# Last stage of a four-stage token kernel: early weight loads, an earlier zero fill, a new order of gathers, and scaling on GpSimd

### Which function is being tuned?

```python
# 1  Gram-Schmidt of U and V (128x32), gated response added to x
hidden + strength * (hidden @ basis @ basis.T[:, :R] @ resp_w.T + resp_b + safety_bias)
# 2  layer norm over D and over tokens, per-sample gamma/beta, then top-2 of 8 experts for each token
gates, idx = top_k(softmax(h_flat @ router_w), 2)
y = sum_k gates[k] * (relu(h @ exp_w1[idx[k]] + exp_b1) @ exp_w2[idx[k]] + exp_b2);  x = x + y
# 3  one of 8 experts for each sample (128 -> 512 -> 128), layer norm
h = gelu(x @ Wi[expert] + bi);  r = h @ Wo[expert] + bo + x
y = (r - mean) * rsqrt(var + 1e-12) * gamma[expert] + beta[expert]
# 4  rotation of groups of four channels by theta and phi of the sample
out = [x0*ct + x1*st, -x0*st + x1*ct, x2*cp + x3*sp, -x2*sp + x3*cp]
```

### What does the change do?

The last stage has eight places for its first weights (`W2`) in the stead of four: the first four are loaded by SyncE during blocks 8, 11, 14 and 17 of the token experts, the next four after the last one; ScalarE loads the others, 14 in the stead of 18. The zero fill of the expert rows is issued from SyncE ahead of the wait for x, in the stead of behind the big weight loads. Five lower gathers go ahead, not seven, with rings of six semaphores. GpSimd does `scaled` for pairs 3 to 9, as two `tensor_scalar` and one `tensor_tensor`, into one of two buffers `yb`; VectorE keeps it for pairs 0, 1, 2 and 10. `FINISH` places the pairs anew, with two pairs behind the last block, not three.

```diff
--- before.py
+++ after.py
@@ -40,10 +40,12 @@
 NB2 = (NS + E * (SPT - 1)) // SPT
 LAG = 2
 LEAD = 4
-EARLY = 7
-LOWER_AT = (1, 2, 4, 5, 7, 8, 10, 11, 13)
+EARLY = 5
+LOWER_AT = (1, 2, 3, 5, 6, 7, 8, 9, 10, 12, 13)
+POOL_SCALED = (3, 4, 5, 6, 7, 8, 9)
+WI_AT = (8, 11, 14, 17)
 RING = 4
-FINISH = {6: (0,), 9: (1,), 11: (2,), 13: (3,), 15: (4,), 16: (5,), 18: (6,), 19: (7,), 21: (8, 9, 10)}
+FINISH = {6: (0,), 8: (1,), 10: (2,), 12: (3,), 13: (4,), 15: (5,), 16: (6,), 18: (7,), 20: (8,), 21: (9, 10)}
 SKIP = 2 * NT
 EPS_GS, EPS_LN, EPS_T, EPS_SP, EPS_L2 = 1e-8, 1e-5, 1e-8, 1e-8, 1e-12
 PI = 3.141592653589793
@@ -259,12 +261,16 @@
         yg = big[:, 0:2 * NT].rearrange("p (i k d) -> p i k d", k=2, d=D)
         x2T = big[:, 2 * NT:3 * NT + P]
         hgb = sb("hgb", [P, 2, P])
+        YF = 3 * NT + P
+        W2 = [panels[:, 0:FF], panels[:, FF:2 * FF], big[:, YF + 6 * D:YF + 6 * D + FF], big[:, YF + 6 * D + FF:YF + 6 * D + 2 * FF]] + [
+            ws[:, r, :] for r in range(RING)]
+        NW2 = len(W2)
         gelu0 = sb("gelu0", [P, 2])[:]
         x2 = sb("x2", [P, RING, D])
         st2, mv2 = sb("st2", [P, 6]), sb("mv2", [P, NB2, 2])
         ve2, rs2 = (sb(n, [P, NB2]) for n in ("ve2", "rs2"))
-        YF = 3 * NT + P
-        yb, yc, ysn = (big[:, YF + k * D:YF + (k + 2) * D].rearrange("p (j d) -> p j d", d=D) for k in (0, 2, 4))
+        yb0, yc, ysn = (big[:, YF + k * D:YF + (k + 2) * D].rearrange("p (j d) -> p j d", d=D) for k in (0, 2, 4))
+        yb = [yb0, panels[:, 2 * FF:2 * FF + 2 * D].rearrange("p (j d) -> p j d", d=D)]
         yn = w2[:].rearrange("p e c d -> p (e c d)")[:, 0:NB2 * D].rearrange("p (j d) -> p j d", d=D)
         yo = w1[:].rearrange("p e f -> p (e f)")[:, 0:NB2 * D].rearrange("p (j d) -> p j d", d=D)
 
...
         hg_ready = [sem(f"hg_ready{i}") for i in range(RING)]
         es_stored = [sem(f"es_stored{i}") for i in range(RING)]
         x_ready = [sem(f"x_ready{i}") for i in range(RING)]
-        ylo_ready = [sem(f"ylo_ready{i}") for i in range(RING)]
+        ylo_ready = [sem(f"ylo_ready{i}") for i in range(EARLY + 1)]
         yhi_ready = [sem(f"yhi_ready{i}") for i in range(RING)]
         w1_ready = sem("w1_ready")
         b2_ready = [sem(f"b2_ready{i}") for i in range(RING)]
@@ -374,6 +380,10 @@
                 sp.dma_start(dst, src).then_inc(ld_small, 16)
             for dst, src in ROWS:
                 sp.dma_start(dst, src).then_inc(ld_rows, 16)
+            sp.wait_ge(gs_zero, 1)
+            for b in range(0, NB1, RING):
+                n = min(RING, NB1 - b)
+                sp.dma_start(edram[b * P:(b + n) * P, :].rearrange("(r p) d -> p r d", p=P), es[:, 0:n, :]).then_inc(rows_zero, 16)
             for r in range(RING):
                 sp.wait_ge(x_ready[r], 16 * (TILES // RING))
             sp.dma_start(w2[:], exp_w2.rearrange("e (c p) d -> p e c d", p=P)).then_inc(ld_w2, 16)
@@ -387,9 +397,6 @@
                                  rows[bass.ds(e, 1), :].rearrange("e d -> (e d)").partition_broadcast(P)).then_inc(gb_ready, 16)
 
             sp.wait_ge(oh88_ready, 1)
-            for b in range(0, NB1, RING):
-                n = min(RING, NB1 - b)
-                sp.dma_start(edram[b * P:(b + n) * P, :].rearrange("(r p) d -> p r d", p=P), es[:, 0:n, :]).then_inc(rows_zero, 16)
             for j in range(NB2):
                 norm_rows(j)
             sp.wait_ge(rows_zero, 16 * ((NB1 + RING - 1) // RING))
@@ -415,18 +422,20 @@
                 sp.wait_ge(es_stored[b % RING], 16 * (b // RING + 1))
                 sp.sem_inc(rows_done, 1)
 
-            def first_weights2(b):
-
-                e = sp.value_load(bex2i[0:1, b - NB1 + RING:b - NB1 + RING + 1], min_val=0, max_val=E - 1)
-                sp.wait_ge(up_ps, b + 1)
-                sp.dma_start(ws[:, b % RING, :], up_weights2(e)).then_inc(wi_ready[b % RING], 16)
+            def first_weights2(j):
+
+                e = sp.value_load(bex2i[0:1, j:j + 1], min_val=0, max_val=E - 1)
+                if j >= RING:
+                    sp.wait_ge(up_ps, NB1)
+                    sp.wait_ge(wi_ready[j % RING], 16)
+                sp.dma_start(W2[j], up_weights2(e)).then_inc(wi_ready[j % RING], 16)
 
             def step1(b, r):
                 store(b, r)
                 if b >= 2:
                     row_done(b - 2)
-                if NB1 - RING <= b < NB1 - 2:
-                    first_weights2(b)
+                if b in WI_AT:
+                    first_weights2(WI_AT.index(b))
                 if b + RING < NB1:
                     bias_rows(b + RING, r)
             sp.wait_ge(places, 1)
@@ -434,10 +443,10 @@
                 bias_rows(b, b)
 
             blocks(NB1, step1)
-            first_weights2(NB1 - 2)
-            first_weights2(NB1 - 1)
             row_done(NB1 - 2)
             row_done(NB1 - 1)
+            for j in range(RING, NW2):
+                first_weights2(j)
 
             def out_of_block(j):
 
@@ -606,10 +615,22 @@
                 if b == NB1 - 1:
                     pool.memset(x2T[:, NT:NT + P], 0.0).then_inc(x2pad_ready, 1)
 
+            def scaled(m):
+
+                pool.wait_ge(rs2_ready, m + 1)
+                pool.wait_ge(n_yg, 2 * m + 2)
+                pool.wait_ge(n_rot, m - 1)
+                for k in range(2):
+                    r = 2 * m + k
+                    pool.tensor_scalar(yb[m % 2][:, k, :], yn[:, r, :], rs2[:, r:r + 1], None, ALU.mult).then_inc(p_scale, 1)
+                pool.wait_ge(p_scale, 2 * (POOL_SCALED.index(m) + 1))
+                pool.tensor_tensor(yb[m % 2], yb[m % 2], gb[:, 2 * m:2 * m + 2, 1, :], ALU.add).then_inc(n_yp, 1)
+
             def gather_y(i, k):
-                done = (ylo_ready, yhi_ready)[k][i % RING]
-                if i >= RING:
-                    pool.wait_ge(done, 16 * (i // RING))
+                ring = (ylo_ready, yhi_ready)[k]
+                done = ring[i % len(ring)]
+                if i >= len(ring):
+                    pool.wait_ge(done, 16 * (i // len(ring)))
                 pool.indirect_dma_start(
                     out=yg[:, i, k, :], out_offset=None, in_=edram,
                     in_offset=bass.IndirectOffsetOnAxis(ap=lohi[:, k, i:i + 1], axis=0)).then_inc(done, 16)
@@ -636,24 +657,37 @@
                 gather_y(i, 1)
                 if i in LOWER_AT:
                     gather_y(EARLY + LOWER_AT.index(i), 0)
-                if i == 11:
+                if i == 9:
                     power(0)
-                if i == 13:
+                if i == 12:
                     power(1)
             power(2)
             power(3)
+            scaled(3)
             rows_out(0)
             rows_out(2)
             power(4)
+            scaled(4)
             rows_out(4)
             power(5)
+            scaled(5)
             rows_out(6)
-            for m in range(6, NB2 // 2 - 1):
-                power(m)
-                rows_out(2 * m - 4)
-            power(NB2 // 2 - 1)
-            for j in range(NB2 - 6, NB2, 2):
-                rows_out(j)
+            power(6)
+            scaled(6)
+            rows_out(8)
+            power(7)
+            scaled(7)
+            rows_out(10)
+            rows_out(12)
+            power(8)
+            scaled(8)
+            rows_out(14)
+            power(9)
+            scaled(9)
+            rows_out(16)
+            power(10)
+            rows_out(18)
+            rows_out(20)
 
 
         @block.scalar
@@ -763,7 +797,7 @@
                 act.wait_ge(hrow_ps, g + 1)
                 act.activation(g128(hrow, g), ps[4 + g % 2][:].rearrange("p (i d) -> p i d", d=D),
                                ACT.Copy).then_inc(hrow_sb, 1)
-            for j in range(RING, RING + 10):
+            for j in range(NW2, NW2 + 8):
                 expert2.append(act.value_load(bex2i[0:1, j:j + 1], min_val=0, max_val=E - 1))
 
 
@@ -799,7 +833,7 @@
             act.wait_ge(ld_w1, 16)
             for b in range(RING - 1):
                 weights1(b, b)
-            for j in range(RING + 10, NB2):
+            for j in range(NW2 + 8, NB2):
                 expert2.append(act.value_load(bex2i[0:1, j:j + 1], min_val=0, max_val=E - 1))
             act.wait_ge(cst2_ready, 1)
             starts2 = [act.value_load(cst2[0:1, j:j + 1], min_val=0, max_val=NT) for j in range(6)]
@@ -825,10 +859,10 @@
                     last = act.activation(hid[:, u, c, :], ps[2 + 2 * (c // 2) + u][:, c % 2 * P:(c % 2 + 1) * P], ACT.Gelu,
                                           bias=bh2[:, c, j:j + 1])
                 last.then_inc(hid2_sb, 1)
-                if j + RING < NB2:
-
-                    w = (NB1 + j) % RING
-                    act.dma_start(ws[:, w, :], up_weights2(expert2[j])).then_inc(wi_ready[w], 16)
+                if j + NW2 < NB2:
+
+                    act.wait_ge(wi_ready[j % RING], 16 * (j // RING + 2))
+                    act.dma_start(W2[j % NW2], up_weights2(expert2[j])).then_inc(wi_ready[j % RING], 16)
 
```

(35 more changed lines are left out.)

### What did one profiled run look like?

How to read it: one execution, slowest core, us unless ns; L and a number is a source line. 1 busy time by engine, 2 the same in 40 slices (tenths; PEclk the granted TensorE clock), 3 DMA queues, 4 the chain that set the end, 5 groups by cost and what they waited for, 6 DMA issues and landing times.

```text
span 292.9 us, 6524 instructions
## 1 busy us (share of the span) xinstructions
PE 216.9 (74%) x1514; PEld 184.0 (63%) x1514; DVE 168.8 (58%) x683; ACT 125.0 (43%) x386; POOL 137.4 (47%) x215
## 2 busy tenths in 40 slices
PE   3666089985897247789999999963927999999600
PEld 1144065455886144589999999962317988899600
DVE  5965286549576995155555555522211458879950
ACT  2323054371633142166666666612003666766300
POOL 4587753101351264744455554162574478235540
PEclk9955555559997556999999999996886799999955
DMA  0211199993333450126445455442322455443110
GB/s 18 41 43 54 36 284 362 300 276 67 88 85 82 84 155 12 54 71 98 112 113 108 108 108 103 95 109 81 109 55 72 138 154 136 142 130 100 36 40 0
DMA packets 38375, 31.17 MB, mean 106 GB/s; under 512 B 7042, under 2 KB 30892, under 8 KB 38340
## 3 DMA queue, kind: packets, MB, share of 16 engines
q1 hardware_dynamic: 32612, 19.75, 26.0%
q0 software_dynamic: 3136, 6.30, 8.9%
q10 hardware_dynamic: 2592, 4.72, 5.6%
HBM read 23.54 MB, written 7.60 MB: 106 GB/s over the span
## 4 chain that ended last, share of the span: by engine, by line
PE 53%; DVE 18%; issue 8%; another core or an unknown queue 6%; POOL 4%; ACT 2%; DMA 2%; SPq 1%; ACTq 1%; POOLq 0%; DVEq 0%
PE bank L1046 19%; PE bank L1066 12%; PE bank L1113 6%; PE bank L938 3%; DVE panels L1203 2%; POOL ohp L586 2%; PE bank L1042 2%; PE bank L1110 1%; PE bank L979 1%; DVE x1r L1299 1%; DVE gsw L1196 1%; PE bank L900 1%; DMA big<-expert_rows,lohi 1%; DVE big L1504 1%
## 5 line engine op out<-in xcount | busy, mean ns | idle before, releaser
L603 POOL DMA_INDIRECT hg<-h_rows,map x39 | 37.1, 950 | 36.5 <-PE bank L1042 29.2
L1066 PE MATMUL bank<-w,hid 128*128 x312 | 42.5, 280 | 8.6 <-DVE es L1451 6.9
L1066 PEld LDWEIGHTS bank<-w,hid 128*128 128x128 f32 x312 | 38.8, 195 | 9.3 <-issue 9.1
L613 POOL DMA_INDIRECT big<-expert_rows,lohi x32 | 30.5, 954 | 28.6 <-SPq L416 7.9
L776 ACT ACTIVATE hid<-bank,bh 128x128 f32<-128x128 f32 x78 | 24.4, 363 | 39.9 <-PE bank L1046 18.3
L1046 PE MATMUL bank<-hgT,ws 128*128 128x128 f32 x312 | 41.2, 275 | 0.0
L1441 DVE TENSOR_SCALAR hid<-bank,bh 128x128 f32<-128x128 f32 x78 | 23.7, 346 | 26.6 <-PE bank L1046 16.8
L1046 PEld LDWEIGHTS bank<-hgT,ws 128*128 128x128 f32 x312 | 37.9, 192 | 0.0
L825 ACT ACTIVATE hid<-bank,bh 128x128 f32<-128x128 f32 x88 | 25.2, 372 | 15.3 <-PE bank L1046 13.0
L1046 PE MATMUL bank<-big,ws 128*128 x176 | 26.7, 298 | 6.6 <-issue 6.3
L1046 PEld LDWEIGHTS bank<-big,ws 128*128 128x128 f32 x176 | 23.1, 204 | 9.7 <-issue 8.9
(11 more groups left out here) (341 smaller groups left out, 390.2 us busy)
## 6 DMA issues: line engine op xcount, KB each, us to landing
ws<-in_L_cond_Wi_dram ACTq DMA_DIRECT2D x18, 256.0 KB
b2blk<-in_L_cond_exp_b_dram SPq DMA_DIRECT2D x39, 64.0 KB
expert_rows<-es SPq DMA_DIRECT2D x39, 64.0 KB
expert_rows<-es SPq DMA_DIRECT2D x9, 256.0 KB, 4.0
w<-in_L_cond_exp_w_dram SPq DMA_DIRECT2D x1, 2048.0 KB, 15.2
gb<-in_L_cond_gamma_dram SPq DMA_DIRECT2D x22, 64.0 KB, 2.9
gb<-in_L_cond_beta_dram SPq DMA_DIRECT2D x22, 64.0 KB, 3.3
h_rows<-big SPq DMA_DIRECT2D x4, 256.0 KB, 3.9
```

The source lines that it names most:

```text
L603: pool.indirect_dma_start(out=hg[:, b % RING, :], out_offset=None, in_=hdram, in_offset=bass.IndirectOffsetOnAxis(ap=map1[:, b:b + 1], axi ...
L613: pool.indirect_dma_start(out=yg[:, i, k, :], out_offset=None, in_=edram, in_offset=bass.IndirectOffsetOnAxis(ap=lohi[:, k, i:i + 1], axis ...
L1066: last = mm(ps[6 + u][:, 0:D], hid[:, u, c, :], w2[:, bass.ds(e, 1), c, :], start=(c == 0), stop=(c == FC - 1))
```

### How long did it take before?

| | before |
|---|---|
| median of 3 | 292.12 us (291.6 to 292.63) |
| the profiled execution | 295.28 us, its span 292.9 us |
| busy: PE, DVE, POOL, ACT | 216.9, 168.8, 137.4, 125.0 us |
| moved by DMA | 31.17 MB, mean 106 GB/s |
| chain that ended last | PE 53%, DVE 18%, issue 8%, unknown queue 6%, POOL 4% |

### What happened to the run time?

The kernel now needs 0.99% more time.

| | before | changed |
|---|---|---|
| median of 22 runs | 294.61 us | 297.45 us |
| ratio to before | | 1.0099 (95%: 1.0065 to 1.0134) |
| the profiled execution | 295.28 us, span 292.9 us | 292.57 us, span 290.8 us |

Slower, by about 2.9 us. The profiled execution of the changed kernel was a quick one: it lies 4.9 us under its own median, and reached the token experts 3.5 to 3.8 us sooner than three kernels with the same first stages.

What follows compares the result with a forecast made beforehand. TensorE was taken to pace the last stage until 270.11 us, then VectorE; after the change GpSimd's queue is the limit. Terms -5.0 and -0.3 take 292.1 to 286.8 us, range 281.5 to 292.5.

Steps and rivals of the forecast that it cites:

- the tail: Last stage behind the last block: last rows ready at about 278.4 instead of 283.4 us, -5.0 us.
- the front: Early weights take two SyncE issues out ahead of the first upper gather at 207.54: -0.3 us; zero fill no gain.
- the length of that queue: Last stage: GpSimd's queue is the limit, from two roots ended at 247.7 to last rows at about 278.4 us.
- 1.7 each (12): GpSimd's scaling per pair: two tensor_scalar at 0.45, half of 1.05, some 0.3 of semaphores; 12 us for seven.
- nine stores: GpSimd's queue behind the gathers: nine stores at 1.04 us each, 9.4 us.
- gaps between instructions: GpSimd's queue behind the gathers: some 1.5 us of issue.
- TensorE sets the pace until its last product ends at 270.11: Last stage before the change: TensorE sets the pace until 270.11 us, from there VectorE sets the end.
- the zero fill brings no gain: Front: the zero fill leaves a busy stretch of DMA where nothing waits for it, so no gain.
- the prediction's case for the other side: Zeros beside x's gathers and late GpSimd scalings make the time about 296 us; slower given 0.18.
- The 0.3 us for the earlier weights: Two SyncE issues leave ahead of the first upper gather at 207.54; the last store must still land, so 0.3 us.
- its main condition: Front: 2.5 MB of zeros hold the gathers of x, Gram-Schmidt and normalisation by 8 us or more.
- Its other condition: Last stage: late scalings on GpSimd hold VectorE's statistics; part of the way to about 296 us.

### Why was the prediction wrong?

It forecast 286.8 us (281.5 to 292.5) against 292.1, by a sum of -5.0 us for the tail and -0.3 for the front. The changed kernel took 297.45 us against 294.61: slower.

**The main cause.** Seven scalings on GpSimd, 2.15 us each, make its in-order queue the last to end. With them all put back on VectorE and everything else of the change kept, the kernel took 291.22 us, 0.987 of before, where the changed kernel took 297.45 and 296.84 us, 1.010 and 1.008 of before (each ratio with an interval of 0.3 to 0.7% to either side). Take the stretch from the start of the last gather to the end of the last rows. Three traces with seven pairs and all eleven stores on GpSimd have 39.5 to 39.6 us, with or without the rest of the change; with none or three pairs there it is 35.7 to 36.7; before it was 37.6. So the scalings cost about 3 us of tail, and two `yb` buffers with the new `FINISH` alone gave about 1 back. Moving nine stores from GpSimd to SyncE and leaving the scalings cut the stretch to 37.1 us and made GpSimd wait for VectorE, though that kernel as a whole took 305.52 us, as SyncE's stores then ended last. So the queue's length makes some 2.5 of the 3.5 us between the changed kernel and the one with all scaling on VectorE (36.1). The other 1.0 no run explains; a cost of the hand-over between the two engines is not ruled out for it.

**The step that failed first: the length of that queue.** The prediction named GpSimd's queue as the limit and gave it 30.7 us, from the end of two roots behind the gathers (247.7) to the last rows (278.4). The trace has 37.2 (243.55 to 280.75). The terms: seven scalings took 15.1 us, 2.15 each, where 1.7 each (12) was forecast, from tensor_scalar rows of 0.45 us that here took 0.65 to 0.68 and half of a 1.05 us row for the sum that here took 0.73 to 0.77; GpSimd waited 2.24 us for VectorE to rotate pair 1 (it frees the buffer that pair 3 takes) before its first scaling, which stood in no sum; nine stores took 10.0 for 9.4; gaps between instructions 2.6 for 1.5. With 37.2 in its place the forecast's own sum gives 284.9 us for the last rows, 2 us later than before (they end at 282.87 there; the 283.4 of the forecast is the start of the last store, 0.6 us behind).

**The step that hid it: what set the end before.** "TensorE sets the pace until its last product ends at 270.11" took the point where the chain leaves TensorE for the end of TensorE's work. In the kernel before, the statistics of the last block stand at 276.33 us, and TensorE was still busy in 5.9 of the 13 us from 270. TensorE needs about 4.4 us for two blocks, VectorE with its scaling some 3.6 (259.12 to 262.74 in the kernel before), so 0.6 us less on VectorE did not bring the last block sooner: its statistics begin 31.1 us after the start of the last gather in the kernel before, 32.4 in the changed one, 31.4 with the scaling back on VectorE. From there to the end of the last rows it is 6.5, 7.2 and 4.7 us. The forecast had the last rows 33.2 us after that gather (278.4 - 245.2), and the shortest one measured is 35.7, with three pairs on GpSimd, so a tail shorter by 5 us was out of reach of a shorter queue too. GpSimd's queue took 4.8 us a pair (245.78 to 274.60 for six), starts last, behind the gathers, and has no room to catch up. Relief of 0.6 us of VectorE a pair was bought with 2.15 us of GpSimd.

**GpSimd against VectorE.** The Trainium skill, "GPSIMD Engine Reference", section 4.1, says to keep elementwise work of two inputs on VectorE, as GpSimd takes about twice as long. The trace agrees: 0.73 to 0.77 us for the 128x256 add on GpSimd, 0.43 for an operation of that size and two inputs on VectorE. As two fused VectorE instructions became three on GpSimd, a pair went from 0.61 to 2.15 us, 3.5 times. The Trainium skill, "SBUF — State Buffer", section "Who interferes with whom", says that a VectorE operation with two SBUF inputs and a GpSimd operation that reads SBUF shut each other out. The trace agrees in direction, and the effect is small: such sums (the lower half of the combination) went from 0.344 to 0.375 us, eleven times 0.03, and took 0.342 with the scaling back on VectorE.

**The front** (zero fill, early weights, fewer gathers ahead). That the zero fill brings no gain held. A price for it stood only in the prediction's case for the other side, in which it holds the loading of x by 8 us; three of the five traces with it show some 1.5 us (below), and no run took it out alone. The 0.3 us for the earlier weights can't be told apart. From the first token gather to the first upper gather (which waits for all 39 blocks) the five traces with the front took 87.1 to 87.8 us, the three without it 89.8 to 92.2; from there to the last gather, with two more gathers in it, 39.6 to 41.2 against 37.3 to 40.3. So the two nearly cancel, and no run says which part of the front does which. The 296 us of the case for the other side were near the mark, but its main condition, x held by 8 us, is in no trace: the loads behind x were issued at 35.49 us against 35.19. Its other condition, late scalings on GpSimd that hold VectorE, did come: behind 270 us VectorE stood 0.59 and 2.10 us waiting for scalings and 0.88 for a root.

**What stays open.** The stretches differ by 3.5 us between the changed kernel and the one with VectorE's scaling, the medians by 5.6 to 6.2, not taken side by side on one chip. Both traces of the changed kernel show executions 3.8 to 4.9 us under its medians, which reached the token experts (at 113.30 and 112.66 us) 3.5 to 4.4 us earlier than three kernels with the same first stages. Had they come there at 116.88, as the trace with VectorE's scaling did, they would have taken 296.2 and 297.3 us (an estimate from these traces), near the medians and 3.8 to 4.9 above that trace's 292.38; that its usual executions lose the time there is in no trace. Put into the kernel before alone, the seven scalings with their buffers and order took 295.64 us against 295.37, a ratio of 1.0002 with 1.2% to either side: whether they cost as much time there is open, though the stretch is the same 39.6 us.

### What carries over to other kernels?

Before work is moved to an engine with slack, lay out that engine's whole in-order queue behind the last thing that it must do first (here the gathers), and see whether the slack lies there and for how many items: three scalings fitted, seven did not. Price a fused instruction that must be split by the parts at their cost in that stage, plus the wait for the first input. Where another engine sets the pace, relief of one buys little, and loading a third up to that pace costs its late start.

### What did the runs show of the hardware?

SyncE needed 60.1 us for 80 stores of 16 KB to addresses from registers, 0.75 us each or 3.0 us a block; GpSimd's scattered store of a whole block holds its queue for 1.0 to 1.1 us on average. Moving nine blocks from the second form to the first put 22 us of issue behind the last rows.

From 28 to 36 us of every trace TensorE, ScalarE and VectorE do little (busy 0.6 to 1.6, 0.3 to 1.1 and 0.6 to 3.5 of the 8 us). In six of the eight traces the profile puts VectorE's long wait there down to an unknown queue ("remote"), in two to a short GpSimd instruction; what holds the engines is not shown. Where the zero fill runs ahead of it (DMA at 282 GB/s from 20 to 28 us in the changed kernel, 53 before), the next Gram-Schmidt step came at 39.5 to 39.6 us in three kernels, against 37.97 to 38.03 in the three without; but at 36.3 and 35.6 in the two traces of the changed kernel, whose instructions are the same up to there. VectorE in that stretch of the kernel before (start us, us, engine, line, operation):

```profile
28.05 0.24 DVE L1203 SCALAR_TENSOR_TENSOR panels<-gsw,gsr,panels 128x16 f32<-128x16 f32 x1
33.59 0.17 DVE L1161 COPY cnt<-bank 128x8 f32<-128x8 f32 x1 [5.30 <-remote]
...
37.97 1.00 DVE L1203 SCALAR_TENSOR_TENSOR panels<-gsw,gsr,panels 128x15 f32<-128x15 f32 x2
```

and of the changed kernel with all scaling on VectorE:

```profile
30.16 0.23 DVE L1229 SCALAR_TENSOR_TENSOR panels<-gsw,gsr,panels 128x16 f32<-128x16 f32 x1
35.65 0.17 DVE L1187 COPY cnt<-bank 128x8 f32<-128x8 f32 x1 [5.26 <-POOL sback L545]
...
39.51 0.60 DVE L1229 SCALAR_TENSOR_TENSOR panels<-gsw,gsr,panels 128x15 f32<-128x15 f32 x2
```

The first token gather starts 77.0 to 78.1 us after that step in all eight traces, so the 1.5 to 4 us by which the step comes sooner or later are carried on to the token experts. That is more than most parts of this change give or cost, and a reason to compare stretches.
